# Full attention: one bank for the value sums, three score banks, and another order of the products in each step

### Which function is being tuned?

```python
q, k, v = proj(wq, bq), proj(wk, bk), proj(wv, bv)     # (B, 16, S, 8), S = 1024
q = q * cos + _rotate_half(q) * sin                    # the same for k
scores = jnp.einsum('bhqd,bhkd->bhqk', q, k) * scale
attn = jax.nn.softmax(scores, axis=-1)
out = jnp.einsum('bhqk,bhkd->bhqd', attn, v)
return out.transpose(0, 2, 1, 3).reshape(B, S, E) @ wo.T + bo
```

### Which lines change?

It does three things together. The value sums of all pairs go to one bank, 7, so T and the output chunks in the loop can no longer be put where the sums lie. Banks 4, 5 and 6 form a ring of three slots: every S takes the next slot, and so do T and, in two pairs, the output's turned chunk and its product. The turned sums leave their slot through a new copy on ScalarE to SBUF (`act_take_turned`, 128x144), and VectorE divides from there. The order of a TensorE step becomes S S V S S M M. ScalarE's copy of the sums moves from behind the four exponentials of its step to between the second and the third, and VectorE's division moves one step later, behind the rows.

```diff
+        SLOTS, SUM_BANK = 3, 7
+        def turns_sums(s):
+            return s // T - 1 if s >= T + LAG + 1 and s % T == LAG + 1 else None
...
+        slot_of, taker_of = {}, []
+        for s in range(STEPS):
+            for n in range(4 * s, 4 * s + 4):
+                slot_of["scores", n] = len(taker_of)
+                taker_of.append((probs, n + 1))
+            if turns_sums(s) is not None:
+                slot_of["sums", turns_sums(s)] = len(taker_of)
+                taker_of.append((turned_taken, turns_sums(s) + 1))
...
+        def slot_bank(*use):
+            return psum[:, 4 + slot_of[use] % SLOTS, :]
+        def wait_for_slot(pe, *use):
+            if slot_of[use] >= SLOTS:
+                tally, count = taker_of[slot_of[use] - SLOTS]
+                pe.wait_ge(*tally.at(count))
...
         def pe_values(pe, s):
-                if g >= 2:
-                    pe.wait_ge(*normed.at(g - 1))
-                if g in OUT_AFTER:
-                    pe.wait_ge(*added.at(g - PER_SEQ - 1))
+                if g:
+                    pe.wait_ge(*taken.at(g))
...
+        def act_take_turned(act, g):
+            act.wait_ge(*turned.at(g + 1))
+            if g:
+                act.wait_ge(*normed.at(g))
+            nc.scalar.copy(turned_sums[:], by_token(turned_bank(g))[:, :, :, 0:D + 1]).then_inc(turned_taken.handle, 1)
...
                 for s in range(STEPS):
-                    ahead = pe_max(pe, s + AHEAD) if s + AHEAD < STEPS else iter(())
-                    for j in range(2):
-                        for half in range(2):
-                            pe_score(pe, s, j, half)
-                            if half == 0:
-                                next(ahead, None)
-                        if j == 0 and s >= LAG:
-                            pe_values(pe, s - LAG)
-                    if s >= T + LAG + 1 and s % T == LAG + 1:
-                        pe_turn_sums(pe, s // T - 1)
...
+                    for half in range(2):
+                        pe_score(pe, s, 0, half)
+                    if s >= LAG:
+                        pe_values(pe, s - LAG)
+                    for half in range(2):
+                        pe_score(pe, s, 1, half)
+                    if s + AHEAD < STEPS:
+                        for _ in pe_max(pe, s + AHEAD):
+                            pass
+                    if turns_sums(s) is not None:
+                        pe_turn_sums(pe, turns_sums(s))
...
                 for s in range(STEPS):
-                    act_exp(act, s)
+                    act_exp(act, s, 0)
                     if s >= T and s % T == LAG - 1:
                         act_take(act, s // T - 1)
+                    act_exp(act, s, 1)
+                    if turns_sums(s) is not None:
+                        act_take_turned(act, turns_sums(s))
...
                     dve_max(dve, s, link)
-                    g = (s - AHEAD - T - LAG - 1) // T
-                    if s >= AHEAD + T + LAG + 1 and (s - AHEAD - T - LAG - 1) % T == 0:
-                        dve_normalise(dve, g, link)
+                    if s >= AHEAD + T + LAG + 2 and (s - AHEAD - LAG - 2) % T == 0:
+                        dve_normalise(dve, (s - AHEAD - LAG - 2) // T - 1, link)
```

More of the change, by code:

```diff
@@ L2222, in pe_max, with turns_out @@
                 yield
+        SLOTS, SUM_BANK = 3, 7
+        def turns_sums(s):
+            return s // T - 1 if s >= T + LAG + 1 and s % T == LAG + 1 else None
+        def turns_out(s, after):
+            c = s // T - PER_SEQ - 1
+            return c if 0 <= c < 2 and s % T == LAG + after else None
+        slot_of, taker_of = {}, []
[6 more added lines that the diff above has]
+                taker_of.append((turned_taken, turns_sums(s) + 1))
+            if turns_out(s, 3) is not None:
+                slot_of["turned", turns_out(s, 3)] = len(taker_of)
+                taker_of.append((out_taken, turns_out(s, 3) + 1))
+            if turns_out(s, 4) is not None:
+                slot_of["out", turns_out(s, 4)] = len(taker_of)
+                taker_of.append((added, turns_out(s, 4) + 1))
+        def slot_bank(*use):
[4 more added lines that the diff above has]
+                pe.wait_ge(*tally.at(count))
         def pe_score(pe, s, j, half):
@@ L2249, in pe_values, with turned_bank, act_exp @@
             last.then_inc(used.handle, 1)
+        def turned_bank(g):
+            return slot_bank("sums", g) if g < PAIRS - 1 else psum[:, SUM_BANK, :]
         def pe_turn_sums(pe, g):
             pe.wait_ge(*taken.at(g + 1))
+            if g < PAIRS - 1:
+                wait_for_slot(pe, "sums", g)
             for n in range(4):
-                last = nc.tensor.transpose(psum[:, 6 + g % 2, n * P:(n + 1) * P], sums[:, g % 2, n * P:(n + 1) * P], core.ident[:])
+                last = nc.tensor.transpose(turned_bank(g)[:, n * P:(n + 1) * P], sums[:, g % 2, n * P:(n + 1) * P], core.ident[:])
             last.then_inc(turned.handle, 1)
-        def act_exp(act, s):
-            for j in range(2):
-                for half in range(2):
[L2260 to L2265, removed]
+        def act_exp(act, s, j):
+            for half in range(2):
+                n = 4 * s + 2 * j + half
+                act.wait_ge(*scores.at(n + 1))
+                if s >= RING // 2 and j == 0 and half == 0:
+                    act.wait_ge(*used.at(s - RING // 2 + 1))
+                nc.scalar.activation(prob[:, (2 * s + j) % RING, half * CHUNK:(half + 1) * CHUNK], slot_bank("scores", n),
+                                     ACT.Exp, scale=float(D) ** -0.5).then_inc(probs.handle, 1)
         def act_take(act, g):
@@ L2324, in act_take_out @@
             act.wait_ge(*out_turned.at(c + 1))
[L2325 removed]
+            nc.scalar.copy(zt[:, c * CHUNK:(c + 1) * CHUNK], turned_out_bank(c)).then_inc(out_taken.handle, 1)
         def dve_add_out(dve, c):
@@ L2419, in _ @@
                 for s in range(STEPS):
[L2420 to L2434 removed]
+                    for half in range(2):
+                        pe_score(pe, s, 0, half)
+                    if s >= LAG:
+                        pe_values(pe, s - LAG)
+                    for half in range(2):
+                        pe_score(pe, s, 1, half)
[4 more added lines that the diff above has]
+                        pe_turn_sums(pe, turns_sums(s))
+                    if turns_out(s, 3) is not None:
+                        pe_turn_out(pe, turns_out(s, 3))
+                    if turns_out(s, 4) is not None:
+                        pe_out(pe, turns_out(s, 4))
                 for s in range(STEPS - LAG, STEPS):
@@ L2519, in _ @@
                     dve_max(dve, s, link)
-                    g = (s - AHEAD - T - LAG - 1) // T
-                    if s >= AHEAD + T + LAG + 1 and (s - AHEAD - T - LAG - 1) % T == 0:
-                        dve_normalise(dve, g, link)
[L2523 to L2526, removed]
+                    if s >= AHEAD + T + LAG + 2 and (s - AHEAD - LAG - 2) % T == 0:
+                        dve_normalise(dve, (s - AHEAD - LAG - 2) // T - 1, link)
+                    if s >= AHEAD and turns_out(s - AHEAD, 4) is not None:
+                        dve_add_out(dve, turns_out(s - AHEAD, 4))
+                for g in range((STEPS - 1 - AHEAD - LAG - 2) // T, PAIRS):
                     dve_normalise(dve, g, link)
```

43 lines of the change are left out of this document (27 added, 16 removed).

### What did one profiled run look like?

How to read it: one execution, slowest core, us unless ns; L and a number is a source line. 1 busy time by engine, 2 the same in 40 slices (tenths; PEclk the granted TensorE clock), 3 DMA queues, 4 the chain that set the end, 5 groups by cost and what they waited for, 6 DMA issues and landing times. The chain is left out here.

```text
span 2489.7 us, 40154 instructions
## 1 busy us (share of the span) xinstructions
PE 2162.1 (87%) x15567; PEld 1186.7 (48%) x15567; DVE 1531.1 (61%) x2855; ACT 1200.1 (48%) x2084; POOL 517.4 (21%) x836
## 2 busy tenths in 40 slices
PE   6988997996988988997899999799669669995799
PEld 3665664664665664454122222244447544442345
DVE  7986986558986985105888888330586783038600
ACT  4764772355765763212477777632335533143221
POOL 4321331104322330004443432000113100000000
PEclk8999998998999999998799999999889889999799
DMA  3000000000000000001111111000001100000000
GB/s 138 4 6 3 4 6 8 2 13 38 4 6 3 4 6 28 1 0 62 55 50 34 49 34 34 10 0 1 5 1 36 54 4 6 0 1 0 1 0 17
DMA packets 47679, 45.15 MB, mean 18 GB/s; under 512 B 33026, under 2 KB 37826, under 8 KB 46722
## 3 DMA queue, kind: packets, MB, share of 16 engines
q1 hardware_dynamic: 38386, 34.90, 4.6%
q0 software_dynamic: 9104, 7.68, 1.3%
HBM read 34.18 MB, written 4.46 MB: 16 GB/s over the span
## 5 line engine op out<-in xcount | busy, mean ns | idle before, releaser
L2264 ACT ACTIVATE fa_prob<-psum 128x512 f32<-128x512 f32 x512 | 292.4, 598 | 122.8 <-PE psum L2231 115.1
L2277 DVE TENSOR_REDUCE fa_top<-psum 128x1 f32<-128x1024 f32 x256 | 303.8, 1219 | 69.5 <-PE psum L2220 69.3
L549 DVE TENSOR_TENSOR scaled<-psum,area_b 128x512 f32<-128x512 f32 x16 | 11.1, 691 | 443.3 <-PE psum L518 443.3
L508 PE MATMUL psum<-hidden_b,area_b 128*128 128x512 f32 x512 | 221.7, 592 | 0.0
L508 PE MATMUL psum<-hidden_a,area_b 128*128 128x512 f32 x512 | 220.4, 592 | 0.0
L773 POOL TENSOR_TENSOR turn_a<-turn_a,turn_b 128x1024 f32<-128x1024 f32 x64 | 151.0, 2360 | 287.2 <-DVE turn_b L991 287.2
L2231 PE MATMUL psum<-fa_stack_q,fa_stack_k 74*128 74x512 bf16 x512 | 198.6, 393 | 11.2 <-ACT fa_prob L2264 4.6
L2188 POOL DMA_DIRECT2D area_a<-fa_parts_dram x240 | 133.1, 557 | 145.1 <-issue 144.8
L790 PE MATMUL psum<-area_a,zt 128*128 128x512 f32 x256 | 135.1, 652 | 24.3 <-ACT k_t L922 14.3
L508 PEld LDWEIGHTS psum<-hidden_a,area_b 128*128 128x128 f32 x512 | 97.3, 190 | 122.5 <-issue 122.5
L508 PEld LDWEIGHTS psum<-hidden_b,area_b 128*128 128x128 f32 x512 | 96.6, 190 | 118.1 <-issue 118.1
(11 more groups left out here) (372 smaller groups left out, 4438.6 us busy)
## 6 DMA issues: line engine op xcount, KB each, us to landing
area_b<-in_L_ffn SPq DMA_DIRECT2D x2, 2888.0 KB, 9.6
fa_stack_q<-fa_parts_dram SPq DMA_DIRECT2D x144, 32.0 KB
fa_stack_k<-fa_parts_dram SPq DMA_DIRECT2D x144, 32.0 KB
area_a<-fa_parts_dram POOLq DMA_DIRECT2D x120, 32.0 KB, 2.3
fa_parts_dram<-fa_prob SPq DMA_DIRECT2D x12, 256.0 KB, 2.8
area_a<-in_L_ffn SPq DMA_DIRECT2D x1, 2482.0 KB, 18.1
moved_halves<-y SPq DMA_DIRECT2D x16, 127.0 KB
area_a<-fa_parts_dram POOLq DMA_DIRECT2D x120, 16.0 KB, 2.3
```

The lines of the kernel that those rows point to most:

```text
L508: last = nc.tensor.matmul(psum[:, 4 + n % 2, :], w(name)[:, k * TF_HID + m * P:k * TF_HID + (m + 1) * P], source[:, c, k, :], start=(k == ...
L2264: nc.scalar.activation(prob[:, (2 * s + j) % RING, half * CHUNK:(half + 1) * CHUNK], psum[:, 4 + n % 2, :], ACT.Exp, scale=float(D) ** -0. ...
L2277: nc.vector.tensor_reduce(top[:, g % 2, j, t:t + 1], psum[:, 2 * j:2 * j + 2, :].rearrange("p a n -> p (a n)"), AX.X, ALU.max, negate=True ...
```

### How fast was the old version?

| what | us |
|---|---|
| three runs: median (lowest to highest) | 2488.49 (2485.77 to 2488.53) |
| profiled execution: span from first to last instruction | 2489.7 |
| PE busy, share of the span | 2162.1, 87% |
| DVE busy | 1531.1, 61% |
| ACT busy | 1200.1, 48% |
| first S to the last addition of this stage | 1203.1 to 1605.9 |

### What was expected?

TensorE's own order was taken to bound the step. Gains of 27.7 + 2.4 + 6.3 - 1.7 = 34.7 us took the span from 2489.7 to 2455.0, the median to 2453.8; range 2446 to 2472.

### Did it help?

Faster: a run takes 1.4% less time than it did.

| | before | changed |
|---|---|---|
| median of 4 runs on one chip, us (lowest to highest) | 2488.51 (2485.77 to 2491.02) | 2457.44 (2452.90 to 2460.49) |
| ratio of the runs, 95% interval | | 0.9864 (0.9851 to 0.9876) |
| span of the profiled execution | 2489.7 | 2457.9 |
| first S to the last addition, same execution | 402.8 | 372.9 |

Faster by 1.36% by the ratio, which makes 33.8 us. The two medians alone are 31.1 us apart, a ratio of 0.9875 that lies at the edge of the interval. The forecast was 34.7 us and a median of 2453.8; the measured median is 3.6 us above it. A second set on another chip gave 0.9850 (0.9830 to 0.9870), with medians 36.0 us apart. In the pages of the two kernels the loop's costliest groups on VectorE and ScalarE (before, then changed) show what shrank: idle time in front of the exponential from 122.8 to 95.4, and of the reduction from 69.5 to 46.6.

A forecast was written before the change was run, and what follows sets the result against it.

The forecast's parts named there:

- T: TensorE's turn of the sums, once a pair: 0.43 us to the next S, nothing hides it; bounds 0.22 and 0.75.
- the signs of being wrong: Ordinary step over 2.7 us, a pair's first S waiting for a DMA, or time outside the loop moving over 2.
- The ordinary step: TensorE's step from V to V: 3.04 us becomes 2.62, 0.42 less, by the order and third bank.
- M behind M: On TensorE the second M starts 0.22 us behind the first, as one kind; bounds 0.21 and 0.32.
- the prediction's rival: On TensorE the second M's weight load cannot overlap: 0.32 us, step 2.72, total 2461; chance 0.16.
- VectorE's two jobs behind each other: Division and rows behind the fifth step's reductions hold the seventh step's second M by 1.02 us; bounds 0.69 to 1.37.
- The pair: Ordinary pair of eight steps: 24.54 us before, 22.41 after, gain 2.13; 27.7 over pairs 1 to 13.
- The two pairs with output products: TensorE waits for VectorE's division before the output chunk and product: 0.9 us more each, -1.7 in the sum.
- The first pair: Start of the loop: some slow steps with less to gain, only the rows as extra job; gain 2.4 us.
- The last two pairs: Loop's end, mostly without M: step from 2.89 us to 2.41 and a little, 0.45 a step, 6.3 in all.
- the rows' DMAs: Rows through DRAM need about 5.3 us from the end of VectorE's job and have 5.9: fits by 0.6.
- The term of 6.3: Gain in us forecast for the last two pairs together, at 0.45 a step.

The follow-up runs named there:

- the second profile: The changed kernel as it is, unedited, profiled again on another chip; 2457.09 us, ratio 0.9850.
- the division earlier: Changed kernel with VectorE's division one step earlier, behind the fourth step's reductions; 2446.52 us, ratio 0.9824.
- the division twice: Changed kernel with the division of 15 pairs made twice on VectorE, one behind the other; 2480.14 us, ratio 0.9942.
- no copy: Kernel with VectorE's division one step earlier, minus ScalarE's copy of the turned sums, so VectorE divides from PSUM; 2461.77 us, ratio 0.9874.
- maxima 12 ahead: Changed kernel with the maxima 12 steps ahead instead of 11, moving the rows to the fourth step's reductions; 2453.87 us, ratio 0.9847.
- the banks alone: Changed kernel with TensorE's order put back to S M S V S M S, the rest kept; 2468.62 us, ratio 0.9915.

### Why was the prediction right, and where it was not?

The mechanism was right in the loop: the shorter step, its four changes of kind, and VectorE's two jobs laid bare. The closeness of the total owes something to luck. By the traces the stage gained 29.9 and 30.5 of the 34.7, and the stage from the first S to the last addition took 372.9, not 368. One of the signs of being wrong that the prediction names did come: the first S of the last pair waits for a DMA. Another, the time outside the stage, moved by about 2 (2086.9 to 2085.0 and 2084.6 in the second profile), but in the other kernels with the same code there it is 2079.6 to 2087.5.

- *The ordinary step* (2.62 from starts in the timeline) measured 2.61 to 2.63. M behind M at 0.22, the one price without a row at full speed, was 0.23; the two starts 0.38 apart of the earlier trace rows had told it. The Trainium skill's sentence (TensorE: Matmul & The Clock Gate, The mechanism) that weight loads overlap only where the row group differs does not hold for these products: the second M uses the same row halves, its weight load takes 0.09, and it starts 0.23 behind a first M that is on record for 0.39. The same section also lets a load run ahead into a background weight buffer, which the prediction's rival left out. The reductions of the earlier trace rows are 1.13 apart by their starts ((18.19 - 1.22) / 15), not 18.19 / 16 = 1.137; nothing changes by it.
- *VectorE's two jobs behind each other*: 1.02 a pair forecast, 1.03 measured (3.65 against 2.62). That it is VectorE's room was shown by moving one job (2.96) and by doubling it (4.47).
- *T* was booked at 0.43 and costs 0.48 (3.09 to 3.11 from V to V).
- *The pair*: 22.41 forecast, 2.61 + 2.63 + 3.65 + 2.61 + 2.63 + 2.61 + 2.63 + 3.09 = 22.46 measured; before 24.62, not 24.54, since one more step of each pair took 3.12. The two pairs with output products lost 1.05 each, booked at 1.7 for both. These small errors cancel, and 13 pairs gave 26.0 as forecast.
- *The first pair* gained 1.7 and 3.4 where 2.4 was forecast, with a clock that is not the change's.
- *The last two pairs* are where the prediction failed. I checked the rows' DMAs for an ordinary pair (5.3 needed, 5.9 there) and took the last pair to be like it. Its steps are 2.4 without M and no stall lengthens them, so the room is 0.54 + 3 x 2.40 - 3.45 = 4.3, and the chain took 5.8 (1541.77 to 1547.58). So even the 5.3 that I counted would not have fitted.
- *The rows' store in the last two pairs* I did not foresee at all. The chain was also slower than it need be: its store took 3.21, and with the 1.44 of the kernel before it would have been about 4.0, which fits (an estimate from these rows). In the last two pairs the store took 1.43 to 1.45 in the five kernels where no "instruction" packet met it, and 2.7 to 3.4 in the five profiles where one did (the changed kernel twice, the division earlier, the division twice, no copy), each time 1.04 to 1.12 beyond that packet's end. And the last pair's waits (1.32 to 1.81) follow their store's time one for one, 1.37 to 1.40 below it. What brings the packet to that moment no run shows, and no run moved the packet alone.
- *What the wait brought*: the wait of 1.81 was followed by a fall of the clock: steps of 3.95, 2.69 and 3.46 where the kernel with maxima 12 ahead has 2.40, 2.40 and 2.59. The term of 6.3 measured 2.1 and 0.9. About 1.3 of the 6.3 was never there: without any wait for rows the same stretch gained 5.0 with the maxima 12 ahead and 4.8 with the banks alone, since not every step fell from 2.88 to 2.40 (one stayed at 2.88, one became 2.59, the last stayed at 1.53).
- *What stays open*: in the trace the stage gained 29.9 (30.5 in the second profile), the span 31.8, the medians 31.1 and 36.0, and the ratios 33.8 and about 37. The first M comes anywhere from 1172 to 1180 us in these profiles though the program in front of it is the same, and what stands behind the last addition takes 881 to 885, so a difference of single spans is uncertain by some us; I did not separate the rest. Nor do the runs tell whether the 0.11 of a change of kind is a drain or the next product's weight load standing bare, which takes 0.09 to 0.10 by its own rows.

### What carries over to other kernels?

Price an in-order TensorE step from the starts of its products, and count the changes of tiling: here each costs 0.11 us, and an order with fewer of them can be worth nearly as much as a bank. When a step gets shorter, every job that hid in another engine's idle time comes out at full price; put it behind the step that is long for another reason. And check a DMA's room in the last turns of a loop too, where the steps are shortest, with its slowest time in the trace and not its usual one.

### What did the runs show of the hardware?

- The same waits on TensorE were followed by half the granted clock in some places and not in others. In the last pair, waits of 1.59, 1.68, 1.74 and 1.81 were (four of four) and one of 1.32 was not; two of 0.88 and 0.74 close together were in 4 of 11 pairs; one of 1.90 was in one pair of two; the wait of 0.74 in an ordinary pair of the changed kernel never was, nor the 1.08 in its pairs with output products. Half clock then lasted some 3 to 14 us. In the kernel with the division twice the falls cost more than the added work: 16.8 against 10.8.
- In the last two pairs the rows' 16 KB store took 1.43 to 1.45 in ten cases, and 2.7 to 3.4 in the ten where a single 16 KB "instruction" packet ran beside it.
- How long the lower level lasts behind the first S differs from execution to execution of one program (14.5 and 10.7 us), and was worth 1.7 us.
- Products of 64 rows in both row halves follow each other 0.22 to 0.23 apart at full clock, so their weight loads of 0.09 hide behind a running product of the same row group.
